# Local attention: normalised queries, one power for both norms, maxima per bank and another order of the engines' work

## The chip, the cores and the metric

The kernel runs on one core of a Trainium2 chip. A core has five engines that work side by side, each with its own queue in order: TensorE (PE: matrix products and transposes, into PSUM), VectorE (DVE), ScalarE (ACT), GpSimd (POOL) and SyncE (SP), which issues the DMA transfers. They wait for one another by semaphores. The metric is the device time of one execution in microseconds (us).

## The reference

The input x is 8 sequences of 1024 tokens with 128 channels. First x = x + layernorm(attention(layernorm(x))) with causal single-head attention. Then x = x + layernorm(F(layernorm(x))), where F has two layers, each with 8-head local attention and a gated feed-forward net. The local attention of a layer is:

```
h = shift_token(x); q, k, v = split(h @ wqkv)            # 8 heads of 64
q = q / |q| * q_scale;  k = k / |k| * k_scale            # norm over the head's 64
q, k = rotary_xpos(q, k)                                 # rotation and scale by position
sim = (8 q) k^T over a window of 64 and the 64 tokens before it, masked causally
x = x + (softmax(sim) @ v) @ wo
```

The rotation and its scale depend on the position alone, and a norm is one number per token and head. So the division by the norm can stand ahead of the rotation, behind it, or in the scores.

## The kernel before

After the first attention the 8192 tokens are 64 tiles of 128 tokens. For each of the two layers there is a **token loop** over the tiles (local attention), and then a loop over 16 groups of four tiles (feed-forward). All weights and x stay in SBUF. The token loop is a software pipeline written out by hand: on each engine a function slot(t) lists the steps of several neighbouring tiles in the order in which the engine takes them, and semaphores that count tiles tie the engines together. Banks of PSUM are single: 0 and 1 hold q and k of a tile, 2 v, 3 and 4 the scores of the even and odd heads, 5 and 2 the turned probabilities, 5 the turned q, 6 the turned h and then the turned k, 7 the outputs.

A tile t passes through these steps (line numbers are those of the profile):

- SyncE loads the shifted h with four transfers (shifted, L270 to L273). TensorE turns it (xt, L1116), ScalarE copies it as the high part (h_evac, L538), VectorE forms the low part (h_low, L845).
- TensorE projects q, k and v in three passes each (qkv, L1027 to L1029). ScalarE squares q and k (square, L545) and copies v (v_evac, L555). SyncE copies v's two halves for this tile and the next (v_shift, L281 and L285).
- VectorE multiplies q and k with the position tables (rotate, L861) and sums the squares by head (sumsq, L851 and L853). GpSimd adds the rotated halves (L415), raises the sums of k to the power -1/2 (8 columns, L432), multiplies k (L438) and raises the sums of q (rq, L443). The q that is turned is not normalised.
- TensorE turns q and k (turn_q L1138, turn_k L1148), ScalarE copies them (q_evac L568, k_evac L573). TensorE forms the scores on top of the mask (wscores, L1190 and L1199).
- VectorE takes the negative row maximum of all eight heads (rowmax, L869) and multiplies it with rq (exp_bias, L878). ScalarE takes eight exponentials exp(rq * s + bias) with their sums (exps, L562), four per bank. VectorE divides by the sums (probs_norm, L885 and L887).
- TensorE turns the probabilities (turn_probs, L1159), ScalarE copies them (pt_evac, L577), TensorE multiplies them with v (values, L1176), ScalarE copies (ot_evac, L581), TensorE projects (project, L1205), VectorE adds to x (residual, L894).

In slot t of the order before, TensorE takes xt and q, k of tile t + 2, v and the turned q and k of tile t + 1, the scores of tile t, values of tile t - 1 and the projection of tile t - 2. At a layer's end VectorE takes the statistics of the first feed-forward group (group_stats, L653) ahead of the last tile's maximum; their data are loaded behind the last tile's v_shift.

## Time and profile before

| What | Value |
|---|---|
| Median of three runs | 1710.78 us (1709.39 to 1711.22) |
| Profiled execution | 1708.29 us, span 1706.5 us |
| TensorE busy | 1456.2 us, 85% of the span |
| VectorE busy | 1326.6 us, 78% |
| ScalarE busy | 1309.3 us, 77% |
| GpSimd busy | 1045.9 us, 61% |
| Mean granted TensorE clock | 0.971 of full speed |

The span runs from the first to the last instruction. Busy shares are means over stages that differ: the first attention takes about the first 250 us, the first layer's token loop lies between 261 and 838 us, its feed-forward groups follow, and then the second layer. An instruction's listed length contains latency that overlaps with its successor, so the distance from start to start is often a little less than the length; where a successor waits for the result, it is a little more.

### The profile page before, as it was taken

The numbers are of one execution on the slowest core, as the hardware profiler recorded it, in microseconds if no ns is written. First come the engines' busy times: TensorE is split into PE (matmuls) and PEld (weight loads), VectorE is DVE, ScalarE is ACT, GpSimd is POOL, SyncE is SP. The second block draws the span as 40 slices with busy tenths as digits, with TensorE's granted clock in tenths as the row PEclk, the third lists the DMA queues.
The fourth block names the chain that finished last, engine by engine and source line by source line (L and its number), as shares of the span: only waits on it lengthen the run. The fifth ranks groups of instructions, "written<-read, shape, count | busy, mean of one in ns | idle before, by whom it ended". The sixth has DMA issues, their size and how long they took to land.

```text
span 1706.5 us, 43870 instructions
## 1 busy us (share of the span) xinstructions
PE 1456.2 (85%) x15904; PEld 1194.9 (70%) x15904; DVE 1326.6 (78%) x3189; ACT 1309.3 (77%) x3797; POOL 1045.9 (61%) x1038
## 2 busy tenths in 40 slices
PE   6999976888888888888699878888888888878990
PEld 3767654777777777777588767777777777757880
DVE  4777766888888888888477788888888888866776
ACT  4676744999999999999544389999999999974445
POOL 4343447777777777777211377777777777751116
PEclk9999997999999999999899999999999999999995
DMA  5000001111111111111112111111111111111113
GB/s 156 2 1 1 1 5 34 37 40 40 40 39 38 40 41 40 41 40 39 38 35 63 29 32 40 41 40 41 40 40 40 41 39 39 40 43 32 37 48 99
DMA packets 126933, 67.23 MB, mean 39 GB/s; under 512 B 89941, under 2 KB 109825, under 8 KB 126721
## 3 DMA queue, kind: packets, MB, share of 16 engines
q1 hardware_dynamic: 126720, 64.42, 16.3%
q8 instruction: 130, 2.13, 0.5%
q14 instruction: 83, 0.67, 0.1%
HBM read 10.10 MB, written 4.19 MB: 8 GB/s over the span
## 4 chain that ended last, share of the span: by engine, by line
PE 53%; ACT 38%; issue 4%; POOL 2%; DVE 2%; ACTq 0%; POOLq 0%; DVEq 0%
ACT region L562 25%; PE PS L1159 9%; ACT region L545 8%; PE PS L1199 7%; PE PS L1276 5%; PE PS L1027 5%; PE PS L1029 5%; PE PS L1028 5%; PE PS L1092 4%; ACT region L568 4%; PE PS L1065 4%; PE PS L1190 3%; PE PS L1080 2%; PE PS L1048 2%; PE PS L1116 1%
## 5 line engine op out<-in xcount | busy, mean ns | idle before, releaser
L562 ACT ACTIVATE region<-PS,wbias,rq 128x128 f32<-128x128 f32 x1024 | 457.7, 475 | 11.7 <-DVE wbias L878 11.7
L415 POOL TENSOR_TENSOR region<-region 128x512 f32<-128x512 f32 x256 | 326.1, 1274 | 125.0 <-DVE region L861 125.0
L861 DVE TENSOR_TENSOR region<-PS,tab 128x1024 f32<-128x1024 f32 x256 | 312.5, 1221 | 72.8 <-ACT region L545 72.5
L432 POOL TENSOR_TENSOR rk<-ss,half_neg 128x8 f32<-128x8 f32 x128 | 211.2, 1650 | 122.4 <-DVE ss L853 122.0
L562 ACT ACTIVATION_READ_ACCUMULATOR region<-PS,wbias,rq 128x1 f32 x1024 | 227.7, 222 | 0.0
L1176 PE MATMUL PS<-region 128*64 128x64 f32 x4096 | 149.1, 226 | 89.3 <-DVE ys L894 89.3
L1159 PE MATMUL PS<-ident,region 128*128 128x128 f32 x1024 | 167.1, 287 | 64.9 <-ACT region L568 64.9
L1176 PEld LDWEIGHTS PS<-region 128*64 128x64 f32 x4096 | 135.0, 139 | 115.8 <-issue 115.8
L443 POOL TENSOR_TENSOR rq<-ss,half_neg 128x8 f32<-128x8 f32 x128 | 209.6, 1637 | 0.0
L1027 PE MATMUL PS<-w_qkv_hi,hT_hi 128*128 128x512 f32 x384 | 176.0, 458 | 11.5 <-DVE hT_lo L845 9.8
L545 ACT ACTIVATE region<-PS 128x512 f32<-128x512 f32 x256 | 154.6, 604 | 39.7 <-PE PS L1029 39.5
L887 DVE TENSOR_TENSOR region<-region,PS 128x512 f32<-128x512 f32 x256 | 175.8, 687 | 8.9
L869 DVE TENSOR_REDUCE wnegmax<-PS 128x8 f32<-128x1024 f32 x128 | 156.7, 1224 | 32.2 <-PE PS L1199 32.2
L1159 PEld LDWEIGHTS PS<-ident,region 128*128 128x128 f32 x1024 | 109.6, 142 | 101.1 <-issue 100.7
L577 ACT ACTIVATE region<-PS 128x512 f32<-128x512 f32 x256 | 155.5, 608 | 15.5 <-PE PS L1159 9.1
L620 ACT ACTIVATE region<-PS,b 128x512 f32<-128x512 f32 (+1 forms) x96 | 66.0, 687 | 128.3 <-PE PS L1029 128.3
L851 DVE TENSOR_REDUCE ss<-region 128x16 f32<-128x1024 f32 x128 | 155.0, 1211 | 0.0
L1029 PE MATMUL PS<-w_qkv_hi,hT_lo 128*128 128x512 f32 x384 | 153.4, 399 | 0.0
L1028 PE MATMUL PS<-w_qkv_lo,hT_hi 128*128 128x512 f32 x384 | 152.2, 396 | 0.0
L1205 PEld LDWEIGHTS PS<-w_o,region 128*128 128x128 f32 x1024 | 134.9, 193 | 15.3 <-ACT region L581 4.6
L374 POOL TENSOR_TENSOR frs<-fmv,eps 128x4 f32<-128x4 f32 x32 | 6.4, 201 | 221.3 <-DVE fmv L657 221.3
L438 POOL TENSOR_TENSOR region<-region,rk 128x512 f32<-128x512 f32 x128 | 133.7, 1045 | 10.1
(127 smaller groups left out, 3424.3 us busy)
## 6 DMA issues: line engine op xcount, KB each, us to landing
region<-region SPq DMA_DIRECT2D x254, 128.0 KB, 2.3
xs<-in_L_attn_x SPq DMA_DIRECT2D x8, 512.0 KB, 4.0
region<-ys SPq DMA_DIRECT2D x128, 32.0 KB, 1.9
region<-ys SPq DMA_DIRECT2D x32, 128.0 KB
out<-region SPq DMA_DIRECT2D x8, 512.0 KB, 3.2
region<-ys SPq DMA_DIRECT2D x128, 28.0 KB, 1.8
region<-ys SPq DMA_DIRECT2D x32, 112.0 KB
w_qkv<-in_L_ffn_wqkv SPq DMA_DIRECT2D x3, 768.0 KB, 4.4
```

The lines of the kernel that those rows point to most:

```text
L415: return pool.tensor_tensor(halves(rsum[:, s * INNER:(s + 1) * INNER]), halves(terms[:, s, 0, :]), halves(terms[:, s, 1, :])[:, :, ::-1, : ...
L432: pool.tensor_tensor(rk[:], ss[:, u, HEADS:], half_neg[:, 0:HEADS], ALU.pow).then_inc(S["rk_ok"], 1)
L443: pool.tensor_tensor(rq[:, u, :], ss[:, u, 0:HEADS], half_neg[:, 0:HEADS], ALU.pow).then_inc(S["rq_ok"], 1)
L545: A(sq[:, s * INNER:(s + 1) * INNER], bank(s), ACT.Square).then_inc(S["k_sq" if s else "q_sq"], 1)
L562: last = A(wprob[:, r, g, :], bank(3 + r, P, g * P), ACT.Exp, bias=wbias[:, h:h + 1], scale=rq[:, u, h:h + 1], accum_out=wrowsum[:, u, 4 * ...
L861: V.tensor_tensor(terms[:, s].rearrange("p a (h d) -> p a h d", d=DH), bank(s).rearrange("p (h d) -> p h d", d=DH).unsqueeze(1).broadcast_ ...
L887: V.tensor_tensor(wprob[:, r], wprob[:, r], wrinv.unsqueeze(2).broadcast_to([P, 4, P]), ALU.mult).then_inc(S["pn_ok"], 1)
L1027: mm(o, a_hi, b_hi, start=True, stop=False)
L1028: mm(o, a_hi, b_lo, start=False, stop=False)
L1029: return mm(o, a_lo, b_hi, start=False, stop=True)
L1159: last = tr(bank(turned[r], P, g * P), wprob[:, r, g, :], ident[:])
L1176: last = mm(bank(7, P, g * P)[rows, q], keys, wpT[:, r, g, q], start=True, stop=True)
```

## The change

The diff is below, cut to its core. In words:

- GpSimd raises all 16 sums of a tile (q and k) to the power -1/2 in one instruction, into one buffer rr. The two additions are functions of their own, that of q a tile later.
- VectorE multiplies the added q with its inverse norms (q_normed, into a new buffer q_nrm), and TensorE turns q_nrm. The scores are then those of normalised queries.
- The row maximum is taken per bank (four heads each), as the bias itself; exp_bias is gone, and the exponentials have no scale operand. The exponentials of a bank wait for that bank's maximum alone.
- SyncE's v_shift is split into values_own(t) and values_on(t - 1), and the loads ahead start one tile earlier.
- Some waits differ, since buffers are shared differently: h_evac waits for the v projection of two tiles ahead, square for the reduction rather than its floor, sumsq for the power of two tiles ahead.
- Each engine's slot(t) is written anew, over six neighbouring tiles; the loops run to TILES + 2.

The new orders of one slot t are:

```
TensorE: project(t-3)  xt(t+2)  qkv(t,v)  turn_q(t)  values(t-2)  qkv(t+2,k)  qkv(t+2,q)  turn_probs(t-1,0)  wscores(t)  turn_k(t+1)  turn_probs(t-1,1)
ScalarE: pt_evac(t-2,0)  k_evac(t)  pt_evac(t-2,1)  exps(t-1,0)  h_evac(t+2)  exps(t-1,1)  q_evac(t)  square(t+2,k)  v_evac(t)  square(t+2,q)  ot_evac(t-2)
VectorE: rotate(t,q)  h_low(t+1)  probs_norm(t-2,0)  probs_norm(t-2,1)  rotate(t+1,k)  sumsq(t+1)  rowmax(t-1,0)  q_normed(t)  rowmax(t-1,1)  residual(t-3)
GpSimd:  q_added(t-1)  k_added(t)  inverse_norms(t)  k_normed(t)
SyncE:   ahead(t+2)  values_on(t-1)  values_own(t)
```

VectorE takes group_stats(0) at the end of its slot 63 and group_norm(0) in its slot 65, behind the last probs_norm; the feed-forward weights are split at the end of slot 1 (before: of slot 0).

```diff
-        rk = sb("rk", [P, HEADS])
-        rq = sb("rq", [P, 2, HEADS])
+        rr = sb("rr", [P, 2 * HEADS])
+        q_nrm = part(INNER)
...
-            def v_shift(l, t, k, last=False):
...
+            def values_own(l, t):
+                k, u = t % 4, t % 2
+                sp.wait_ge(S["v_ok"], l * TILES + t + 1)
+                sp.dma_start(wvs[u * WINDOW:(u + 1) * WINDOW, u, :], wv[0:WINDOW, k, :]).then_inc(S[f"vs_hi{u}"], DMA)
+            def values_on(l, t):
+                k, u = t % 4, t % 2
+                sp.wait_ge(S["v_ok"], l * TILES + t + 1)
+                if t:
+                    sp.wait_ge(S["o_ps"], l * TILES + t)
+                sp.dma_start(wvs[u * WINDOW:(u + 1) * WINDOW, 1 - u, :], wv[WINDOW:P, k, :]).then_inc(S[f"vs_lo{u}"], DMA)
...
                 ahead(0)
+                ahead(1)
                 for t in range(TILES):
-                    ahead(t + 1)
-                    v_shift(l, t, t % 4, last=t == TILES - 1)
+                    ahead(t + 2)
+                    if t:
+                        values_on(l, t - 1)
+                    values_own(l, t)
...
-                def norms(t):
...
+                def q_added(t):
...
+                    pool.wait_ge(S["q_rot"], G + 1)
                     if G:
-                        pool.wait_ge(S["q_turned"], G)
+                        pool.wait_ge(S["q_ok"], G)
                     rotated(0).then_inc(S["q_sum"], 1)
+                def k_added(t):
+                    G = l * TILES + t
                     pool.wait_ge(S["k_rot"], G + 1)
                     if G:
                         pool.wait_ge(S["k_ok"], G)
                     rotated(1).then_inc(S["k_sum"], 1)
+                def inverse_norms(t):
+                    G = l * TILES + t
+                    pool.wait_ge(S["ss_ok"], G + 1)
+                    if G:
+                        pool.wait_ge(S["q_ok"], G)
+                    pool.tensor_tensor(rr[:], ss[:, t % 2, :], half_neg[:], ALU.pow).then_inc(S["rr_ok"], 1)
+                def k_normed(t):
+                    G = l * TILES + t
+                    pool.wait_ge(S["rr_ok"], G + 1)
+                    pool.wait_ge(S["k_sum"], G + 1)
                     if G:
                         pool.wait_ge(S["k_turned"], G)
...
-                                       rk[:].unsqueeze(2).broadcast_to([P, HEADS, DH]), ALU.mult).then_inc(S["k_ok"], 1)
+                                       rr[:, HEADS:].unsqueeze(2).broadcast_to([P, HEADS, DH]), ALU.mult).then_inc(S["k_ok"], 1)
...
+                for t in range(TILES + 1):
+                    if t >= 1:
+                        q_added(t - 1)
+                    if t < TILES:
+                        k_added(t)
+                        inverse_norms(t)
+                        k_normed(t)
...
                 def h_evac(t):
                     act.wait_ge(S["xt_ps"], l * TILES + t + 1)
+                    if t >= 2:
+                        act.wait_ge(S["v_ps"], l * TILES + t - 1)
...
                 def square(t, s):
-                        act.wait_ge(S["ss_ok"], G)
+                        act.wait_ge(S["ss_sum"], G)
...
                 def exps(t, r):
-                    act.wait_ge(S["nm_ok"], G + 1)
+                    act.wait_ge(S["mx_ok"], 2 * G + r + 1)
-                        last = A(wprob[:, r, g, :], bank(3 + r, P, g * P), ACT.Exp, bias=wbias[:, h:h + 1], scale=rq[:, u, h:h + 1],
+                        last = A(wprob[:, r, g, :], bank(3 + r, P, g * P), ACT.Exp, bias=wnegmax[:, h:h + 1],
                                  accum_out=wrowsum[:, u, 4 * r + g:4 * r + g + 1])
...
                 def sumsq(t):
+                    if G >= 2:
+                        dve.wait_ge(S["rr_ok"], G - 1)
...
+                def q_normed(t):
+                    G = l * TILES + t
+                    dve.wait_ge(S["rr_ok"], G + 1)
+                    dve.wait_ge(S["q_sum"], G + 1)
+                    if G:
+                        dve.wait_ge(S["q_turned"], G)
+                    V.tensor_tensor(q_nrm.rearrange("p (h d) -> p h d", d=DH), rsum[:, 0:INNER].rearrange("p (h d) -> p h d", d=DH),
+                                    rr[:, 0:HEADS].unsqueeze(2).broadcast_to([P, HEADS, DH]), ALU.mult).then_inc(S["q_ok"], 1)
-                def rowmax(t):
...
-                def exp_bias(t):
...
+                def rowmax(t, r):
+                    dve.wait_ge(S["sc_ps"], l * TILES + t + 1)
+                    V.tensor_reduce(wnegmax[:].rearrange("p (g r) -> p r g", r=2)[:, r, :],
+                                    bank(3 + r).rearrange("p (g c) -> p g c", c=P),
                                     AX.X, ALU.max, negate=True).then_inc(S["mx_ok"], 1)
...
                 def turn_q(t):
-                    pe.wait_ge(S["q_sum"], G + 1)
+                    pe.wait_ge(S["q_ok"], G + 1)
-                        last = tr(bank(5, P, c * P), rsum[:, c * P:(c + 1) * P], ident[:])
+                        last = tr(bank(5, P, c * P), q_nrm[:, c * P:(c + 1) * P], ident[:])
...
```

## Rows read from the trace of the kernel before

**Rows 1.** Chain of waits, 600 to 650 us: shares by line.

```profile
by line: ACT region L562 40.0%; PE PS L1159 13.4%; ACT region L545 13.0%; PE PS L1199 8.9%; ACT region L568 6.0%; issue 4.6%; PE PS L1190 4.1%; PE PS L1029 3.0%; PE PS L1028 2.8%; PE PS L1027 2.3%; PE PS L1116 2.0%; ACTq L544 0.2%
```

**Rows 2.** Busy time by engine, first layer's token loop: stretch, length, each engine.

```profile
300.00:842.00 542.00, 468.25 (x6295) 394.51 (x6295) 439.58 (x748) 488.22 (x1539) 409.12 (x302) 0.99 0.18 40
```

**Rows 3.** Timeline of VectorE, one tile: start, length, instruction, idle before.

```profile
607.25 0.28 DVE L845 TENSOR_TENSOR hT_lo<-PS,hT_hi 128x128 fp32r<-128x128 f32 x1
607.78 1.23 DVE L869 TENSOR_REDUCE wnegmax<-PS 128x8 f32<-128x1024 f32 x1 [0.25 <-PE PS L1199]
609.04 0.17 DVE L878 TENSOR_TENSOR wbias<-wnegmax,rq 128x8 f32<-128x8 f32 x1
609.71 1.23 DVE L861 TENSOR_TENSOR region<-PS,tab 128x1024 f32<-128x1024 f32 x1 [0.51 <-ACT region L545]
611.47 0.19 DVE L885 RECIPROCAL PS<-wrowsum 128x4 f32<-128x4 f32 x1 [0.53 <-ACT region L562]
611.69 0.69 DVE L887 TENSOR_TENSOR region<-region,PS 128x512 f32<-128x512 f32 x1
612.30 0.28 DVE L894 TENSOR_TENSOR ys<-ys,PS 128x128 f32<-128x128 f32 x1
612.50 1.22 DVE L861 TENSOR_TENSOR region<-PS,tab 128x1024 f32<-128x1024 f32 x1
...
614.55 1.21 DVE L851 TENSOR_REDUCE ss<-region 128x16 f32<-128x1024 f32 x1
...
615.88 0.28 DVE L845 TENSOR_TENSOR hT_lo<-PS,hT_hi 128x128 fp32r<-128x128 f32 x1
```

**Rows 4.** Timeline of ScalarE, exponentials of the token loop.

```profile
603.17 0.48 ACT L562 ACTIVATE region<-PS,wbias,rq 128x128 f32<-128x128 f32 x1
603.51 0.23 ACT L562 ACTIVATION_READ_ACCUMULATOR region<-PS,wbias,rq 128x1 f32 x1
603.60 0.49 ACT L562 ACTIVATE region<-PS,wbias,rq 128x128 f32<-128x128 f32 x1
```

**Rows 5.** Timeline of ScalarE, first attention: an exponential with bias alone.

```profile
25.89 0.37 ACT L494 ACTIVATE region<-PS,negmax 128x128 f32<-128x128 f32 x1 [2.02 <-DVE negmax L714]
26.15 0.19 ACT L494 ACTIVATION_READ_ACCUMULATOR region<-PS,negmax 128x1 f32 x1
```

**Rows 6.** Groups by line and shape: count, busy us, mean ns, idle before.

```profile
L714 DVE TENSOR_REDUCE negmax<-PS 128x1 f32<-128x512 f32 x8 | 5.4, 678 | 0.6 <-PE PS L1067 0.6
...
L399 POOL TENSOR_TENSOR rstd<-rstd,half_neg 128x3 f32<-128x3 f32 x66 | 56.2, 851 | 5.2
...
L376 POOL TENSOR_TENSOR frs<-frs,half_neg 128x4 f32<-128x4 f32 x32 | 32.2, 1008 | 2.5
...
L432 POOL TENSOR_TENSOR rk<-ss,half_neg 128x8 f32<-128x8 f32 x128 | 211.2, 1650 | 122.4 <-DVE ss L853 122.0
...
L415 POOL TENSOR_TENSOR region<-region 128x512 f32<-128x512 f32 x256 | 326.1, 1274 | 125.0 <-DVE region L861 125.0
...
L438 POOL TENSOR_TENSOR region<-region,rk 128x512 f32<-128x512 f32 x128 | 133.7, 1045 | 10.1
```

**Rows 7.** DMA issues: count, size, us to landing (shifts of v).

```profile
region<-region SPq DMA_DIRECT2D x254, 128.0 KB, 2.3
```

**Rows 8.** Timeline, first layer's start: h_low, the square behind it, its rotation.

```profile
276.54 0.28 DVE L845 TENSOR_TENSOR hT_lo<-PS,hT_hi 128x128 fp32r<-128x128 f32 x1
...
278.04 0.60 ACT L545 ACTIVATE region<-PS 128x512 f32<-128x512 f32 x1 [1.41 <-PE PS L1029]
...
278.67 1.22 DVE L861 TENSOR_TENSOR region<-PS,tab 128x1024 f32<-128x1024 f32 x1
```

**Rows 9.** Timeline of VectorE, first layer's end: the feed-forward's first load.

```profile
826.60 0.29 DVE L653 BATCH_NORM_STATS2 fst<-region 128x6 f32<-128x128 f32 x1 [5.90 <-issue]
```

**Rows 10.** Timeline, end of the kernel: two sums of SBUF tensors.

```profile
1693.69 0.99 POOL L465 TENSOR_TENSOR region<-region,xs 128x384 f32<-128x384 f32 x1
1693.71 1.66 DVE L1020 TENSOR_TENSOR region<-region,xs 128x640 f32<-128x640 f32 x1 [1.08 <-ACT region L636]
```

More of the change, by code:

```diff
@@ L132, in build_program @@
         ss = sb("ss", [P, 2, 2 * HEADS])
-        rk = sb("rk", [P, HEADS])
-        rq = sb("rq", [P, 2, HEADS])
+        rr = sb("rr", [P, 2 * HEADS])
+        q_nrm = part(INNER)
         wnegmax = sb("wnegmax", [P, HEADS])
-        wbias = sb("wbias", [P, HEADS])
         wrowsum = sb("wrowsum", [P, 2, HEADS])
@@ L894, in residual, with here @@
                     V.tensor_tensor(yt, yt, bank(7, DIM), ALU.add).then_inc(S["updated"], 1)
+                def here(t):
+                    return 0 <= t < TILES
                 def slot(t):
-                    new, cur = t + 2 < TILES, t >= 0
-                    if new:
-                        h_low(t + 2)
-                    if cur:
-                        rowmax(t)
-                        exp_bias(t)
-                    if new:
-                        rotate(t + 2, 0)
-                    if cur:
-                        probs_norm(t, 0)
-                    if t >= 2:
-                        residual(t - 2)
-                    if new:
-                        rotate(t + 2, 1)
-                    if cur:
-                        probs_norm(t, 1)
-                    if new:
-                        sumsq(t + 2)
-                for t in range(-2, TILES - 1):
-                    slot(t)
-                    if t == 0:
+                    if here(t):
+                        rotate(t, 0)
+                    if here(t + 1):
+                        h_low(t + 1)
+                    if here(t - 2):
+                        probs_norm(t - 2, 0)
+                        probs_norm(t - 2, 1)
+                    if t == TILES + 1:
+                        group_norm(0, 0)
+                    if here(t + 1):
+                        rotate(t + 1, 1)
+                        sumsq(t + 1)
+                    if here(t - 1):
+                        rowmax(t - 1, 0)
+                    if here(t):
+                        q_normed(t)
+                    if here(t - 1):
+                        rowmax(t - 1, 1)
+                    if here(t - 3):
+                        residual(t - 3)
+                    if t == 1:
                         ff_weights()
+                    if t == TILES - 1:
+                        group_stats(0, 0)
                 def group_stats(g, gu):
@@ L934, in group_low @@
                     V.tensor_tensor(hcT_lo[:], hcT, hcT_hi[:].bitcast(f32), ALU.subtract).then_inc(S["c_lo"], 1)
-                group_stats(0, 0)
-                slot(TILES - 1)
-                residual(TILES - 2)
-                group_norm(0, 0)
+                for t in range(-1, TILES + 2):
+                    slot(t)
                 V.memset(hid_tail[64:P], 1.0).then_inc(S["ones"], 1)
@@ L1206, in project, with here @@
                     last.then_inc(S["wo_ps"], 1)
+                def here(t):
+                    return 0 <= t < TILES
                 def slot(t):
-                    new, nxt, cur = t + 2 < TILES, 0 <= t + 1 < TILES, t >= 0
-                    if new:
+                    if here(t - 3):
+                        project(t - 3)
+                    if here(t + 2):
                         xt(t + 2)
@@ L1214, in slot @@
                             pe.wait_ge(S["stream"], 2 * l + 1)
-                    if cur:
+                    if here(t):
+                        qkv(t, 2)
+                        turn_q(t)
+                    if here(t - 2):
+                        values(t - 2)
+                    if here(t + 2):
+                        qkv(t + 2, 1)
+                        qkv(t + 2, 0)
+                    if here(t - 1):
+                        turn_probs(t - 1, 0)
+                    if here(t):
                         wscores(t)
-                    if t >= 1:
+                    if here(t + 1):
+                        turn_k(t + 1)
+                    if here(t - 1):
                         turn_probs(t - 1, 1)
-                    if new:
-                        qkv(t + 2, 0)
-                        qkv(t + 2, 1)
-                    if nxt:
-                        turn_q(t + 1)
-                        qkv(t + 1, 2)
-                    if t >= 2:
-                        project(t - 2)
-                    if nxt:
-                        turn_k(t + 1)
-                    if t >= 1:
-                        values(t - 1)
-                    if cur:
-                        turn_probs(t, 0)
-                for t in range(-2, TILES - 1):
+                for t in range(-2, TILES + 2):
                     slot(t)
@@ L1243, in turn_h @@
                     last.then_inc(S["c_t_ps"], 1)
-                slot(TILES - 1)
-                turn_probs(TILES - 1, 1)
-                project(TILES - 2)
-                values(TILES - 1)
                 pe.wait_ge(S["v_ok"], (l + 1) * TILES)
```

73 lines of the change are left out of this document (26 added, 47 removed).

## The prediction

> **What bounds the kernel now.** I read four views. First the chain of waits over a stretch of the token loop (the 128 local-attention tiles, 64 in each of two layers): the exponentials of L562 hold 40% of it, the other ScalarE lines 19%, TensorE most of the rest and VectorE nothing [rows 1]. Second, the busy time by engine over the first layer's loop: per tile of 8.63 us (the period is the distance of the two h_low rows, 607.25 and 615.88 [rows 3]) ScalarE is busy 488.22/542 = 90%, 7.77 us; TensorE 86%, 7.45; VectorE 81%, 7.0; GpSimd 75%, 6.5 [rows 2]. No engine is full: the loop is a ring that passes through ScalarE and TensorE in turn. Third, VectorE's timeline of one tile: three waits, 0.25 + 0.51 + 0.53 = 1.29 us, so 7.34 us from start to start [rows 3]. Fourth, ScalarE's timeline of the exponentials: one every 0.43 us, of which the accumulator read is 0.09 [rows 4].
>
> There are some 62 full periods in a layer, 124 in all, so 0.1 us per tile is worth 12.4 us. That is the scale for everything below.
>
> **ScalarE.** The exponential loses its per-row scale (rq) and keeps a per-row bias. The first attention has this very form, exp of 128x128 with a bias column alone: its accumulator read follows 0.26 us after it (25.89 to 26.15) [rows 5], against 0.34 in the loop (603.17 to 603.51) [rows 4]. With the same 0.09 to the next one, an exponential comes every 0.35 us instead of 0.43, eight of them 2.80 instead of 3.48. I take 0.69 us per tile off; the ends are 0 (if the start-to-start time is held by the read) and 0.9 (the difference of the durations, 0.48 and 0.37, times eight) [rows 4, 5]. The seven evacuations and squares are the same in number. Load: 7.77 - 0.69 = 7.1 us.
>
> **VectorE.** Removed: the 1024-wide maximum (1.26 start to start) and the bias product (0.17) [rows 3]. Added: two 512-wide maxima, whose row is 678 ns [rows 6], and the query normalisation, a 512-wide product, nearest to the probability product of L887, 687 ns, 0.61 start to start [rows 3]. An independent successor starts about 0.08 before the end (687 to 0.61), so I take 0.60 + 0.60 + 0.61. The new order of one tile from the first maximum is: maximum 0.60, query product 0.61, maximum 0.60, residual 0.20, rotation of q 1.22, h_low 0.28, two times reciprocal and product 0.83 = 1.66, rotation of k 1.22, sum of squares with its floor 1.33 (614.55 to 615.88) [rows 3]. Sum 7.72 us. If the three new ones don't overlap with what follows, 7.96.
>
> **GpSimd.** Two powers of 8 columns become one of 16. The rows for 3, 4 and 8 columns are 851, 1008 and 1650 ns [rows 6]: 0.16 us per column and 0.37 fixed, so 16 columns take 0.37 + 16 x 0.16 = 2.9 us. Upper end 3.3, two of 8; lower end 1.65, if the width were free. The line through three rows fits better than either, so 2.9. With two additions of 1.27 and the product of 1.05 [rows 6] GpSimd has 6.5 us per tile.
>
> **TensorE** does the same transposes and products: 7.45 us. **SyncE** issues the same six transfers per tile. The half of v for the next tile (values_on) moves behind the four loads of h for tile t+4, which wait for xt of tile t+2, and waits as before for values of the tile ahead. Its own reader, values, stands two slots behind, over 10 us, and the h loads are read two slots later too, so the move costs nothing; if that cover were gone, one such transfer, 2.3 us to landing [rows 7], would show as TensorE idle ahead of L1176.
>
> **The added waits.** The power waits for the query product of the tile ahead, since rr is one buffer; behind it on GpSimd are the k product and both additions, and TensorE's turned keys wait for the first of these. The query product waits for the power and the sum of q; behind it on VectorE are the second maximum and the residual. h_evac waits for the v projection of two tiles ahead; behind it is the second bank of exponentials. The floor of the sum of squares waits for a power two tiles old, which is long done. The walk below puts times on the first three.
>
> **The ring that is left.** So VectorE has most to do, 7.72 us, and I walk its order with the new waits, time 0 at the start of the first exponentials. First bank 0 to 1.40, h_evac to 1.6, second bank to about 3.1. VectorE: query product, second maximum, residual, rotation of q, h_low at 2.5, probability products 2.8 to 4.4 (the second needs 3.1: no wait). Then the rotation of k, which needs ScalarE's square of k, which needs the k projection, which needs this h_low. From the start of an h_low to the start of the square that hung on it is 276.54 to 278.04 = 1.50 us, with ScalarE waiting for it all the while; the square takes 0.60 and the rotation that reads its bank starts 0.03 behind its end [rows 8], so 2.13, where VectorE's own work in between is 0.28 + 1.66 = 1.94. VectorE waits 0.19. Period: 7.72 + 0.19 = 7.91 us. Beside it: scores of the next tile start behind the second probability product at 4.7 and end at 6.1, the maximum takes them at 7.2, 1.1 late; the turned keys need the k product at 4.6 (power 0.6 to 3.5) and are asked for at 5.9; the sum of q stands at 5.8 and its product is due at 7.8; the v projection ends some 0.2 ahead of h_evac; ScalarE, held a little by the turned keys, reaches the next exponentials at 7.6, against 7.91. What is late next is therefore ScalarE, by 0.3 us, and TensorE, which is busy 94% of the period.
>
> **The sum.** 124 x (8.63 - 7.91) = 89 us off. Filling: ahead of the first scores stand now a power of 16 (+1.25), an addition (1.27) and the query product (0.69), while the maximum is halved: some +3 us a layer. Emptying: VectorE still stands idle for the first feed-forward load (5.90 us [rows 9]), now behind the maxima of tile 62 instead of ahead of that of tile 63, and the last tiles run without rotations; I put it at 2 us a layer less, bounds -4 to +4. 1708.3 (profiled execution: span 1706.5 and 1.8 around it) - 89 + 6 - 4 = 1621; the median of the runs shown is 2.5 above the profiled one: **1624 us**.
>
> **A contention that speaks against it.** Near the end a GpSimd sum of two SBUF tensors starts at 1693.69 and takes 0.99; a VectorE sum of two SBUF tensors starts 0.02 later and takes 1.66, and if it began its own work when GpSimd ended, at 1694.68, that took 0.69 of the 1.66: it stood until GpSimd was through [rows 10]. The query product is of this kind (both inputs in SBUF; the probability product has one in PSUM). GpSimd's only work that can meet it is the addition of k, since its power waits for the product itself. That addition starts when k is rotated and takes 1.27; VectorE needs 1.33 + 0.60 = 1.93 to get to the product. Margin 0.6. The Trainium skill, "SBUF — State Buffer", section "Who interferes with whom", has the rule: a VectorE instruction with two SBUF inputs contends with a GpSimd instruction that reads SBUF, and the loser blocks for the whole instruction. The trace agrees, by the 0.97 us that this sum stood there.
>
> **Rivals.**
> 1. GpSimd's ring. With that lock the circle is product, power, k product, addition of q, addition of k, product: 0.69 + 2.9 + 1.05 + 2.55 + some 0.5 of handing over = 7.7, just under 7.91. For it: the margin is only 0.2, and the power is extrapolated; at 3.3 to 3.6 the circle is 8.1 to 8.4. Against: the power's rows lie on a line. Mean 8.3: 124 x 0.33 = 41 off, 1708.3 - 41 + 4 + 2.5 = 1674 us.
> 2. The exponentials don't get cheaper: the change doesn't do what its words say of the scale. Then the circle exponentials 3.66, q evacuation 0.48, square 0.60, rotation 1.22, squares summed 1.33, maximum 0.68 and 0.08 of handing over closes at 8.05: 72 off, 1641. Against: a row of the same form.
> 3. The link over TensorE is hidden and VectorE runs without a wait: 7.72, 113 off, 1600. Against: 0.19 us must come from somewhere, and TensorE has little slack.
> 4. Slower: one power of 16 costs far more than two of 8. GpSimd's own sum, power + 3.6 + 0.2, passes 8.63 from a power of 4.8 us (with the lock in the circle from 3.9); each 0.1 us above costs 12.4 us; at 0.26 us per column it would be 4.5, a circle of 9.3, and 1790 us. For it: only that no row has 16 columns. Against: three rows on a line.
>
> **How the numbers follow.** Forecast 0.55; rival 1 0.19; rival 2 0.08; rival 3 0.10; slower 0.05; no change, if small misses of all kinds eat 0.7 us a tile, 0.03. Around the forecast the three products' overlap (7.72 to 7.96 of VectorE's sum) and the edges give 1605 to 1650. The range reaches down to rival 3 and up through rivals 2 and 1: 1595 to 1678. A measurement of this kernel can tell 0.2%, 3.4 us, from no change; only the last two cases reach it: faster 0.91, same 0.03, slower 0.06.
>
> **What would show it.** Right: the distance of two h_low rows near 7.9; exponentials 0.35 apart; VectorE idle some 0.2 per tile and nearly all of it ahead of the rotation of k; the power near 2.9; GpSimd idle ahead of its power behind the query product. Rival 1: the query product longer than 0.8 us. Rival 2: exponentials still 0.43 apart. Rival 4: a power above 4. The prediction is wrong if the period is above 8.3, or if an idle time of ScalarE or TensorE that I have put beside VectorE's chain stands on it.

## The result and the profile after

The changed kernel takes **1625.18 us** (median of four runs, 1623.86 to 1625.98) against 1710.11 us for the kernel before (four runs, 1709.39 to 1711.22). The ratio is 0.950, 95% interval 0.9486 to 0.9519. The forecast was 1624 us. The profiled execution took 1624.95 us, with a span of 1622.9 us.

The chain of waits over the same stretch as [rows 1], shares by line:

```profile
by line: issue 23.0%; DVE wnegmax L896 19.0%; DVE ss L870 17.1%; DVE region L880 14.4%; ACT region L559 7.3%; PE PS L1049 6.0%; PE PS L1051 2.9%; DVE region L891 2.9%; PE PS L1050 2.8%; DVE ys L914 2.7%; DVE hT_lo L862 2.5%; DVE ss L872 0.9
```

Here the exponentials (40% before) are gone and VectorE's maxima (L896), sums of squares (L870) and rotations (L880) hold half of it. The 23% of "issue" is time for which this view names no cause. Busy time by engine in the first layer's token loop (stretch, length, then PE, PEld, DVE, ACT, POOL, the granted clock, DMA), the answer to [rows 2]:

```profile
300.00:770.00 470.00, 454.85 (x6091) 379.43 (x6081) 456.87 (x777) 429.90 (x1496) 383.11 (x238) 1.00 0.19 43
```

VectorE is busy 97% (81% before), TensorE 97%, ScalarE 91%, GpSimd 82%. VectorE's timeline of one tile, the answer to [rows 3]:

```profile
603.95 0.28 DVE L862 TENSOR_TENSOR hT_lo<-PS,hT_hi 128x128 fp32r<-128x128 f32 x1
604.15 0.17 DVE L905 RECIPROCAL PS<-wrowsum 128x4 f32<-128x4 f32 x1
...
604.96 0.18 DVE L905 RECIPROCAL PS<-wrowsum 128x4 f32<-128x4 f32 x1
605.18 0.69 DVE L907 TENSOR_TENSOR region<-region,PS 128x512 f32<-128x512 f32 x1
605.98 1.23 DVE L880 TENSOR_TENSOR region<-PS,tab 128x1024 f32<-128x1024 f32 x1
607.12 1.21 DVE L870 TENSOR_REDUCE ss<-region 128x16 f32<-128x1024 f32 x1
608.37 0.42 DVE L872 TENSOR_SCALAR ss<-ss 128x16 f32<-128x16 f32 x1
608.70 0.68 DVE L896 TENSOR_REDUCE wnegmax<-PS 128x4 f32<-128x512 f32 x1
609.30 0.67 DVE L891 TENSOR_TENSOR region<-region,rr 128x512 f32<-128x512 f32 x1
609.90 0.68 DVE L896 TENSOR_REDUCE wnegmax<-PS 128x4 f32<-128x512 f32 x1
...
610.69 1.21 DVE L880 TENSOR_TENSOR region<-PS,tab 128x1024 f32<-128x1024 f32 x1
611.83 0.28 DVE L862 TENSOR_TENSOR hT_lo<-PS,hT_hi 128x128 fp32r<-128x128 f32 x1
```

The period is 611.83 - 603.95 = 7.88 us; over 52 tiles (312.37 to 722.14) it is 7.880. The line to look at is 608.37: the floor of the sums, a maximum with a constant on 16 columns, takes 0.42 us. The small operation on 8 columns in [rows 3] takes 0.17. GpSimd in the same tile:

```profile
602.25 2.91 POOL L441 TENSOR_TENSOR rr<-ss,half_neg 128x16 f32<-128x16 f32 x1 [1.37 <-DVE region L891]
605.24 1.04 POOL L449 TENSOR_TENSOR region<-region,rr 128x512 f32<-128x512 f32 x1
606.24 2.51 POOL L419 TENSOR_TENSOR region<-region 128x512 f32<-128x512 f32 x2
610.12 2.91 POOL L441 TENSOR_TENSOR rr<-ss,half_neg 128x16 f32<-128x16 f32 x1 [1.37 <-DVE region L891]
```

The two additions end at 606.24 + 2.51 = 608.75 and the floor at 608.79. ScalarE's exponentials, the answer to [rows 4], and the groups of both operations that the prediction had to extrapolate or transfer:

```profile
601.54 0.37 ACT L576 ACTIVATE region<-PS,wnegmax 128x128 f32<-128x128 f32 x1
601.81 0.19 ACT L576 ACTIVATION_READ_ACCUMULATOR region<-PS,wnegmax 128x1 f32 x1
601.90 0.36 ACT L576 ACTIVATE region<-PS,wnegmax 128x128 f32<-128x128 f32 x1
```

```profile
L441 POOL TENSOR_TENSOR rr<-ss,half_neg 128x16 f32<-128x16 f32 x128 | 372.6, 2911 | 172.3 <-DVE region L891 172.0
L576 ACT ACTIVATE region<-PS,wnegmax 128x128 f32<-128x128 f32 x1024 | 365.2, 383 | 16.3 <-DVE wnegmax L896 2.7
```

One exponential every 0.35 us, a power of 2.91 us, and GpSimd idle 172 us ahead of its power, waiting for the query product.

### The profile page after: what moved, and what is told of

The parts are those of the page before. It is cut to its first block, busy times and chain, and to the rows that moved or that the text cites. A ratio compares the mean times of both kernels' runs of the same rounds, so it can differ in the third digit from the quotient of the medians.

```text
span 1622.9 us, 44245 instructions
## 1 busy us (share of the span) xinstructions
PE 1463.7 (90%) x15904; PEld 1189.2 (73%) x15904; DVE 1386.8 (85%) x3317; ACT 1216.4 (75%) x3797; POOL 998.7 (62%) x910
## 4 chain that ended last, share of the span: by engine, by line
PE 39%; DVE 35%; issue 16%; ACT 7%; POOL 2%; DMA 0%; ACTq 0%; POOLq 0%; SPq 0%; DVEq 0%
DVE wnegmax L896 10%; DVE ss L870 9%; DVE region L880 9%; PE PS L1049 7%; PE PS L1296 5%; PE PS L1051 5%; PE PS L1050 5%; ACT region L559 5%; PE PS L1114 5%; PE PS L1087 4%; PE PS L1102 2%; PE PS L1070 2%; DVE region L891 2%; DVE hT_lo L862 2%; DVE ys L914 2%
## 5 line engine op out<-in xcount | busy, mean ns | idle before, releaser
L441 POOL TENSOR_TENSOR rr<-ss,half_neg 128x16 f32<-128x16 f32 x128 | 372.6, 2911 | 172.3 <-DVE region L891 172.0
L576 ACT ACTIVATE region<-PS,wnegmax 128x128 f32<-128x128 f32 x1024 | 365.2, 383 | 16.3 <-DVE wnegmax L896 2.7
L880 DVE TENSOR_TENSOR region<-PS,tab 128x1024 f32<-128x1024 f32 x256 | 312.0, 1219 | 29.1 <-ACT region L559 15.3
L576 ACT ACTIVATION_READ_ACCUMULATOR region<-PS,wnegmax 128x1 f32 x1024 | 226.9, 222 | 0.0
L896 DVE TENSOR_REDUCE wnegmax<-PS 128x4 f32<-128x512 f32 x256 | 173.6, 679 | 8.8 <-PE PS L1221 8.8
L1181 PE MATMUL PS<-ident,region 128*128 128x128 f32 x1024 | 156.3, 276 | 19.9 <-DVE region L907 18.1
L870 DVE TENSOR_REDUCE ss<-region 128x16 f32<-128x1024 f32 x128 | 154.8, 1209 | 0.3
L1181 PEld LDWEIGHTS PS<-ident,region 128*128 128x128 f32 x1024 | 124.8, 142 | 38.4 <-DVE region L907 21.0
L1227 PE MATMUL PS<-w_o,region 128*128 128x128 f32 x1024 | 137.0, 277 | 4.2 <-ACT region L595 4.2
L449 POOL TENSOR_TENSOR region<-region,rr 128x512 f32<-128x512 f32 x128 | 133.6, 1044 | 10.0
L1221 PE MATMUL PS<-region 64*64 64x128 f32 x4096 | 135.5, 272 | 0.0
```

Source lines behind the costliest of these rows:

```text
L441: pool.tensor_tensor(rr[:], ss[:, t % 2, :], half_neg[:], ALU.pow).then_inc(S["rr_ok"], 1)
L576: last = A(wprob[:, r, g, :], bank(3 + r, P, g * P), ACT.Exp, bias=wnegmax[:, h:h + 1], accum_out=wrowsum[:, u, 4 * r + g:4 * r + g + 1])
L870: V.tensor_reduce(ss[:, t % 2, :], sq.rearrange("p (h d) -> p h d", d=DH), AX.X, ALU.add).then_inc(S["ss_sum"], 1)
L880: V.tensor_tensor(terms[:, s].rearrange("p a (h d) -> p a h d", d=DH), bank(s).rearrange("p (h d) -> p h d", d=DH).unsqueeze(1).broadcast_ ...
L896: V.tensor_reduce(wnegmax[:].rearrange("p (g r) -> p r g", r=2)[:, r, :], bank(3 + r).rearrange("p (g c) -> p g c", c=P), AX.X, ALU.max, n ...
L1181: last = tr(bank(turned[r], P, g * P), wprob[:, r, g, :], ident[:])
```

## The experiments

All runs: three rounds beside the kernel before, ratios to that. Shares of a period are turned into time with the 124 full periods of the prediction.

**Question 1: what are the cheaper exponentials worth, and what the order?**

The scale operand back, with a column of ones:

```diff
-  last = A(wprob[:, r, g, :], bank(3 + r, P, g * P), ACT.Exp, bias=wnegmax[:, h:h + 1],
+  last = A(wprob[:, r, g, :], bank(3 + r, P, g * P), ACT.Exp, bias=wnegmax[:, h:h + 1], scale=one_col[:, 0:1],
```

> The changed kernel with a scale operand in the exponentials again, a column of ones, so that each has the form of before (bias column and scale column). Theory A: an exponential comes every 0.43 us again; the q evacuation and the square of k start 0.7 later behind the exponentials, the square of k had 0.4 of that to spare, so the rotation of k comes about 0.3 later; period 8.15 to 8.2, time 1625 + 124 x 0.3 = 1662. Theory B: all of the gain is the new order, ScalarE has room: time 1625 to 1630. Theory C: all of the gain is the cheaper exponentials: back to 1700 or more.

Measured: 1648.57 us, 0.9644 (0.9629 to 0.9658). The mean exponential is 467 ns against 383, and the period 8.06 us (600.84 to 608.90). The chain of waits of 600 to 650 us has them back in front:

```profile
by line: ACT region L578 41.4%; issue 21.4%; DVE ss L872 17.1%; DVE wnegmax L898 9.7%; ACT region L561 7.8%; ACT hT_hi L554 2.0%; DVE ss L874 0.9%; DVE region L882 0.8%; ACTq L570 0.5%; ACTq L569 0.2%
```

So the operand costs 84 ns of each exponential, although it multiplies by one. Eight of them are 0.67 us per tile, but the period grows by 0.18 only (the expectation had 0.3, and so 13 us too much): without the operand another ring closes at 7.88.

The kernel before with only the scale taken out (this leaves out the division of q by its norm: bias and exponentials take the scores as they are):

```diff
-  last = A(wprob[:, r, g, :], bank(3 + r, P, g * P), ACT.Exp, bias=wbias[:, h:h + 1], scale=rq[:, u, h:h + 1],
+  last = A(wprob[:, r, g, :], bank(3 + r, P, g * P), ACT.Exp, bias=wnegmax[:, h:h + 1],
```

> The kernel before with its exponentials without the scale operand, and with the row maximum as bias; everything else stays, the bias product included. It leaves the division of q by its norm out of the scores. Theory A: in the order of before all eight exponentials lie on the circle (40% of its chain of waits), so 0.69 us per tile come off until VectorE's waits are used up, about 0.6: period 8.0, time 1710 - 74 = 1636. Theory B: the gain is the order's, and the exponentials alone bring less than 20 us: above 1690.

Measured: 1618.48 us, 0.9466 (0.9452 to 0.948); period 7.90. That is 18 us below the expectation. One edit of one operand, in the old order, is worth as much as the whole change. Of VectorE's three waits in [rows 3], the one for the square stays at 0.51, the one for the exponentials shrinks from 0.53 to 0.17, and the one for the scores, 0.25, is gone (the maximum starts at 602.06, as the h_low ahead of it ends):

```profile
603.99 1.23 DVE L861 TENSOR_TENSOR region<-PS,tab 128x1024 f32<-128x1024 f32 x1 [0.51 <-ACT region L545]
605.39 0.19 DVE L885 RECIPROCAL PS<-wrowsum 128x4 f32<-128x4 f32 x1 [0.17 <-ACT region L562]
```

But this kernel doesn't normalise q. The whole change but the new order does: one power, the query product, maxima per bank, no scale, with each engine's old order and the query product behind the rotation of q. Of its diff only VectorE's order is shown:

```diff
                     if cur:
-                        rowmax(t)
-                        exp_bias(t)
+                        rowmax(t, 0)
+                        rowmax(t, 1)
                     if new:
                         rotate(t + 2, 0)
+                    if 0 <= t + 1 < TILES:
+                        q_normed(t + 1)
```

> The change without its order: the kernel before in its old order, with one power of 16 columns, the q product on VectorE behind the rotation of q, maxima per bank as the bias and exponentials without scale. Theory A: the cheaper exponentials need normalised queries, and these need the new order: in the old one TensorE turns q in the same slot in which the power of 2.9 and the product have to be done, so it waits some 2 us there, of which its later waits give back 1; the period comes to 8.8 to 9.3 and the time to 1730 to 1790, slower than before. Theory B: the order is worth little and the gain is the cheaper exponentials': 1620 to 1640.

Measured: 2036.86 us, 1.1895 (1.1856 to 1.1933). The sign was right, the size far too small: two periods are 12.1 and 10.6 us, and the mean is 8.63 + (2036.9 - 1711.4)/124 = 11.3. The group of the turned queries on TensorE, and two tiles of the query product (L871) with GpSimd's k product (L439):

```profile
L1140 PE MATMUL PS<-ident,region 128*128 128x128 f32 x512 | 99.1, 325 | 314.0 <-DVE region L871 314.0
```

```profile
607.15 0.99 DVE L871 TENSOR_TENSOR region<-region,rr 128x512 f32<-128x512 f32 x1
...
618.86 1.41 DVE L871 TENSOR_TENSOR region<-region,rr 128x512 f32<-128x512 f32 x1
```

```profile
606.55 1.04 POOL L439 TENSOR_TENSOR region<-region,rr 128x512 f32<-128x512 f32 x1
...
618.68 1.04 POOL L439 TENSOR_TENSOR region<-region,rr 128x512 f32<-128x512 f32 x1
```

TensorE waits 314 us for the query product, 2.45 us a tile. The other thing to see is the product's length, 1.41 us where it takes 0.67 in the changed kernel: started 0.18 behind a k product that ends at 619.72, it ends 0.55 after that. Behind the waits TensorE is also slower: its mean granted clock over 300 to 820 us is 0.90 (1.00 before), and after the idle 2.21 us ahead of 608.19 it stands at 0.50 (1.2 GHz) from 608.2 to 610.4, where a matmul of L1030 takes 0.63 us; at 604.66, at 1.00 (2.4 GHz), it took 0.39. How the lost time divides between the wait and the clock this run does not tell. So the price of a query that must be normalised before it is turned is a longer way from rotation to TensorE, and the new order is what hides it. The gain comes from the exponentials; the order makes it affordable, as far as this one placement of the product in the old order shows.

**Question 2: does the link h_low, projection, square set the period?** TensorE projects q ahead of k, which puts the square of k later:

```diff
-                        qkv(t + 2, 1)
                         qkv(t + 2, 0)
+                        qkv(t + 2, 1)
```

> The changed kernel with the projection of q ahead of that of k on TensorE in each slot; ScalarE still squares k first. Theory A: the link h_low, projection of k, square of k, rotation of k is on the circle, with VectorE waiting 0.19 us for it; the second projection ends 0.69 us later than the first, so the period grows by 0.69 to 8.57, and the time by 85 us to 1710. Theory B: VectorE's own work sets the period and the link has room: less than 20 us more.

Measured: 1689.46 us, 0.9887 (0.987 to 0.9903), period 8.38.

```profile
605.14 1.23 DVE L880 TENSOR_TENSOR region<-PS,tab 128x1024 f32<-128x1024 f32 x1 [0.81 <-ACT region L559]
...
607.53 0.23 DVE L872 TENSOR_SCALAR ss<-ss 128x16 f32<-128x16 f32 x1
```

The delay shows as 0.81 us of VectorE idle ahead of the rotation of k. In the changed kernel the same gap, from the end of the product at 605.18 + 0.69 = 605.87 to the rotation at 605.98, is 0.11, so 0.70 came on top, the 0.69 that was expected. The period grew by 0.50 only, since the floor fell from 0.42 to 0.23 us. A wait ahead of the floor is partly paid by the floor, so the floor's extra time is not VectorE's own: it ends at a moment that another engine sets. The link alone does not set the period either, or the whole 0.70 would show.

**Question 3: what holds the floor?** My theory: GpSimd's additions, which read and write SBUF as the floor does, hold it until they are through. The rival: it is VectorE's own wait for the reduction ahead of it. First the floor moved behind the first maximum:

```diff
-                    dve.wait_ge(S["ss_sum"], G + 1)
+
+                def floored(t):
+                    dve.wait_ge(S["ss_sum"], l * TILES + t + 1)
                     V.tensor_scalar(ss[:, t % 2, :], ss[:, t % 2, :], NORM_MIN2, None, ALU.max).then_inc(S["ss_ok"], 1)
...
                         rowmax(t - 1, 0)
+                    if here(t + 1):
+                        floored(t + 1)
```

> The changed kernel with one step moved: the floor of the sum of squares (one VectorE instruction of 16 columns) stands behind the first row maximum instead of ahead of it. Theory A: in the changed kernel the floor takes 0.43 us instead of 0.17 because GpSimd is in an addition that reads SBUF until 608.75 and the floor ends at 608.79; the circle runs through VectorE, so those 0.25 us are on it. Moved, the floor finds GpSimd idle (it then waits for the query product) and takes 0.17 again; the first maximum comes 0.25 earlier, ScalarE reaches the next exponentials 0.2 earlier than now needed, so the period falls from 7.88 to about 7.67 and the time by 124 x 0.21 = 26 us, to 1599. Theory B: the circle runs through TensorE and ScalarE and VectorE only looks full; then the time stays within 4 us of 1625 and VectorE's idle time grows by 0.25 per tile.

Measured: **1578.8 us**, 0.9235 (0.9221 to 0.9249), 20 us under the expectation. VectorE, then GpSimd, then busy time by engine, 300 to 740 us:

```profile
607.60 1.21 DVE L870 TENSOR_REDUCE ss<-region 128x16 f32<-128x1024 f32 x1
608.73 0.68 DVE L898 TENSOR_REDUCE wnegmax<-PS 128x4 f32<-128x512 f32 x1
609.32 0.16 DVE L874 TENSOR_SCALAR ss<-ss 128x16 f32<-128x16 f32 x1
609.40 0.68 DVE L893 TENSOR_TENSOR region<-region,rr 128x512 f32<-128x512 f32 x1
```

```profile
606.73 2.52 POOL L419 TENSOR_TENSOR region<-region 128x512 f32<-128x512 f32 x2
```

```profile
300.00:740.00 440.00, 440.00 (x6001) 372.79 (x5990) 429.25 (x765) 416.55 (x1471) 377.09 (x235) 1.00 0.20 46
```

The floor takes 0.16 us; the additions are through at 609.25, 0.07 ahead of it. Reduction to maximum is 1.13 us, where reduction, floor and maximum took 1.58 before; the move also saves 0.12, since the floor began 1.25 behind the reduction it waits for and the maximum begins 1.13 behind it. With the 0.08 from floor to product now in the period, the saving is 0.38 us: 7.50, so 124 x 0.38 = 47 us. TensorE is now listed as busy in all of the stretch; what sets the 7.50 was not tested.

This run removes both causes, so by itself it doesn't tell them apart. The next does: the sums in PSUM, the floor at its old place (VectorE then waits for its rotation to have read the bank).

```diff
-                    V.tensor_reduce(ss[:, t % 2, :], sq.rearrange("p (h d) -> p h d", d=DH), AX.X, ALU.add).then_inc(S["ss_sum"], 1)
+                    raw = bank(1, 2 * HEADS)
+                    dve.wait_ge(S["k_rot"], G + 1)
+                    V.tensor_reduce(raw, sq.rearrange("p (h d) -> p h d", d=DH), AX.X, ALU.add).then_inc(S["ss_sum"], 1)
                     dve.wait_ge(S["ss_sum"], G + 1)
-                    V.tensor_scalar(ss[:, t % 2, :], ss[:, t % 2, :], NORM_MIN2, None, ALU.max).then_inc(S["ss_ok"], 1)
+                    V.tensor_scalar(ss[:, t % 2, :], raw, NORM_MIN2, None, ALU.max).then_inc(S["ss_ok"], 1)
```

> The changed kernel with the sums of squares written to PSUM (the bank of k, free by then) and the floor reading them there, at its old place; the sum first waits for the rotation that read this bank. Theory A: the floor's 0.43 us are a wait for GpSimd at SBUF; with its input in PSUM it takes about 0.2, although GpSimd's addition still runs. The first maximum comes 0.25 earlier, the added wait costs about 0.08: period 7.70, time 1625 - 22 = 1603. Theory B: the floor is long for another reason (the wait for the sum just ahead of it): it stays at 0.43 and the time at 1625 to 1635.

Measured: 1624.13 us, 0.9494 (0.948 to 0.9509): no gain.

```profile
606.02 1.22 DVE L882 TENSOR_TENSOR region<-PS,tab 128x1024 f32<-128x1024 f32 x1
607.38 1.23 DVE L872 TENSOR_REDUCE PS<-region 128x16 f32<-128x1024 f32 x1
608.65 0.17 DVE L874 TENSOR_SCALAR ss<-PS 128x16 f32<-128x16 f32 x1
```

```profile
606.28 2.53 POOL L419 TENSOR_TENSOR region<-region 128x512 f32<-128x512 f32 x2
```

The floor starts and takes its 0.17 us while the additions run to 608.81. It waits for its reduction as before, so that wait is not what made it 0.42 long. That it ran beside the additions this tile hardly shows, as they have only 0.16 us left when it starts: a floor held as before would have ended some 0.02 later. Early in each layer they have more left:

```profile
282.89 0.17 DVE L874 TENSOR_SCALAR ss<-PS 128x16 f32<-128x16 f32 x1
```

```profile
280.76 2.50 POOL L419 TENSOR_TENSOR region<-region 128x512 f32<-128x512 f32 x2
```

Here the floor is through at 283.06 and the additions at 283.26; in the second layer, at 941.01, they have 0.25 left and the floor again takes 0.17. In the changed kernel, with its source in SBUF, a floor that started 0.29 ahead of the additions' end (275.49) took 0.32. So where its source lies decides whether it is held, on the evidence of these two tiles. The time missed because the added wait costs 0.22 (rotation to reduction 1.36 us, 1.14 before), about what the floor gave back.

Then the other side: GpSimd's work made longer by splitting the power, with the floor at its old place.

```diff
-                    pool.tensor_tensor(rr[:], ss[:, t % 2, :], half_neg[:], ALU.pow).then_inc(S["rr_ok"], 1)
+                    pool.tensor_tensor(rr[:, HEADS:], ss[:, t % 2, HEADS:], half_neg[:, 0:HEADS], ALU.pow).then_inc(S["rk_ok"], 1)
+                    pool.tensor_tensor(rr[:, 0:HEADS], ss[:, t % 2, 0:HEADS], half_neg[:, 0:HEADS], ALU.pow).then_inc(S["rr_ok"], 1)
```

> The changed kernel with the power of 16 columns cut into two of 8, k first, both behind the same waits: about 0.38 us more on GpSimd per tile (2 x 1.65 against 2.91) and nothing else. GpSimd stands idle 1.37 us per tile in the changed kernel, waiting for the query product. Theory A: it is on the circle all the same: q product, power, k product, both additions, then the floor on VectorE, which can't run before the addition of k is through, then the first maximum, then the q product again; 2.91 + 1.0 + 2.5 + 0.6 + 0.67 and some 0.2 of handing over = 7.88, the measured period. Then 0.38 more make the period 8.26 and the time 1625 + 47 = 1672. Theory B: the 1.37 us of idle time are slack, the circle runs through VectorE and the projection of k: 1625, within 4 us.

Measured: 1672.87 us, 0.9779 (0.9763 to 0.9796), theory A to 1 us.

```profile
607.17 0.82 DVE L874 TENSOR_SCALAR ss<-ss 128x16 f32<-128x16 f32 x1
```

```profile
605.44 2.51 POOL L419 TENSOR_TENSOR region<-region 128x512 f32<-128x512 f32 x2
609.32 1.65 POOL L441 TENSOR_TENSOR rr<-ss,half_neg 128x8 f32<-128x8 f32 x1 [1.37 <-DVE region L893]
```

GpSimd has 0.38 us more to do, still idles its 1.37 us per tile, and the period is 8.27, longer by 0.39. The floor is 0.82 long and ends at 607.99, 0.04 behind the additions (607.95). This is the ring of the changed kernel: query product, power, k product, two additions, floor, maximum, query product. GpSimd sets the period with 1.37 us of idle time in each tile, because its idle time is part of the ring.

The two edits together (the floor moved as in the first diff of this question, the power split as in the last) ask how near the moved floor stands to the additions:

> The floor moved behind the first row maximum, and the power of 16 columns split into two of 8, so that GpSimd's work per tile grows by about 0.38 us (2 x 1.65 in place of 2.91). In the floor run GpSimd idles 0.99 us of each tile and its additions end at 609.25, 0.07 us ahead of the floor at 609.32. If a GpSimd operation of two SBUF inputs holds off a VectorE operation that reads and writes SBUF alone, the additions now end at 609.63 and floor and product wait for them: the ring product, powers, k product, additions, floor is about 0.84 + 3.28 + 1.0 + 2.5 + 0.15 = 7.8 us, 0.28 more than 7.50, and the time is about 1579 + 124 x 0.28 = 1614 us, with GpSimd still idle about 0.9 us per tile. Without such a lock GpSimd's idle time takes the 0.38 us in: period 7.50, 1579 us.

Measured: 1599.14 us, 0.9354 (0.934 to 0.9367), between both, period 7.69 (601.00 to 608.69).

```profile
608.69 0.33 DVE L876 TENSOR_SCALAR ss<-ss 128x16 f32<-128x16 f32 x1
608.94 0.68 DVE L895 TENSOR_TENSOR region<-region,rr 128x512 f32<-128x512 f32 x1
```

```profile
606.48 2.51 POOL L419 TENSOR_TENSOR region<-region 128x512 f32<-128x512 f32 x2
609.76 1.65 POOL L441 TENSOR_TENSOR rr<-ss,half_neg 128x8 f32<-128x8 f32 x1 [0.77 <-DVE region L895]
```

The floor is stretched again and ends 0.03 behind the additions (608.99), so the ring closes even here, and the 0.07 us of margin in the version with the moved floor is all there is. The ring was put at 7.77 and is 7.69: its last step was put at 0.15 and is -0.05, as the product starts that much ahead of the additions' end by the profile, while the two powers took 0.11 more.

**Question 4: the end of a layer.** The statistics for the feed-forward, for whose data VectorE stands idle, one slot later:

```diff
-                    if t == TILES - 1:
+                    if t == TILES:
                         group_stats(0, 0)
```

> The changed kernel with the statistics of the first feed-forward group one VectorE slot later (end of slot 64 instead of 63). In the changed kernel VectorE stands there 7.93 us for a load, with tile 62's probabilities queued behind, which the last tile's scores wait for. Theory A: that wait is on the way of the layer's end; moved, some 7 us per layer go, 14 in all: 1611. Theory B: the load is what is late, and the feed-forward part waits for it anyway: within 4 us of 1625.

Measured: 1609.84 us, 0.9413 (0.9398 to 0.9429). Together with the moved floor:

> The floor of the sums moved behind the second maximum's predecessor (the first row maximum) and the layer's statistics taken at the end of slot 64, both edits together. If they act at different places (the floor on each of 124 periods, the statistics once per layer at the turn), their gains add: 1579 - 15 = 1564 us, period 7.50, idle ahead of the statistics gone as in the statistics run alone. If the end of the layer in the floor run is paced by something else (TensorE, which is busy in all of its steady periods), the second gain is smaller: 1572 to 1579.

Measured: **1562.85 us**, 0.914 (0.9124 to 0.9155): the gains add. Ahead of the statistics, the changed kernel and then this one:

```profile
782.74 0.29 DVE L670 BATCH_NORM_STATS2 fst<-region 128x6 f32<-128x128 f32 x1 [7.93 <-issue]
```

```profile
761.34 0.29 DVE L670 BATCH_NORM_STATS2 fst<-region 128x6 f32<-128x128 f32 x1 [1.92 <-issue]
```

The wait fell by 6.0 us in the first layer (in the second from 7.97 to 1.42), and the time by 15 to 16 in all. The remainder is only in part explained. With the statistics alone moved, the first layer's feed-forward begins 6.7 us earlier (its first L958 at 792.34 against 799.06) and its last group 8.1 earlier (905.13 against 913.19). There TensorE's granted clock is 1.00 (2.4 GHz) over the feed-forward's first matmuls, 794.5 to 798.0, where the changed kernel has 0.50 (1.2 GHz) from 801.5 to 803.9; the idle time of TensorE that ends just ahead of 785 us is 3.53 us against 8.06. For the last version this can't be followed: its profiled execution took 1568.09 us, 5 more than its median. This version beats both kernels, 147 us under the kernel before.

## Why the prediction came out near, step by step

**Held.** Cheaper exponentials: pitch 0.35 us as transferred from [rows 5]. Taking the operand out gave the size of the whole gain in the old order; putting it back into the changed kernel cost 23 of the 85 us, as its period of 7.88 hides the rest. (The Trainium skill, "ScalarE: Activation LUTs", section "What ACT_TABLE_LOAD costs", gives about 93 ns for each operand of 128x1. The means 475 and 383 ns, 92 apart, agree; with a column of ones it was 84.) The power on the line through [rows 6]: 2.91. The query product and the half maximum, 0.67 and 0.68. The link wait ahead of the rotation of k: by the timeline 605.98 - 605.18 - 0.61 = 0.19, as put; both its ends are 0.1 shorter than the prediction had them.

**Failed: what VectorE's period is made of.** Forecast 7.91, measured 7.88, but by two errors of opposite sign. The rotations stand 1.14 us ahead of their successors and not 1.22, and h_low 0.20 and not 0.28, since I took lengths where starts count: 0.24 too much. The reduction with its floor takes 1.58 from start to start and not 1.33: 0.25 too little. The small ones, 0.04 the other way, make the 0.03.

**Failed: the contention, in its place.** The prediction found in [rows 10] that a VectorE operation can stand until a GpSimd operation on SBUF is through, and asked it of the query product alone, "GpSimd's only work that can meet it". The floor, ahead of it in VectorE's order, was not asked; in [rows 3] it is a small part of the 1.33 us from reduction to h_low. It met the additions in nearly every tile. The profile before holds a warning, early in the first layer, where the floor ends at 276.63, 0.04 behind two GpSimd additions:

```profile
275.64 0.99 DVE L853 TENSOR_SCALAR ss<-ss 128x16 f32<-128x16 f32 x1
```

```profile
274.09 2.50 POOL L415 TENSOR_TENSOR region<-region 128x512 f32<-128x512 f32 x2
```

There 124 of the 128 floors meet no addition and take 0.17 or 0.18 us, so the steady tiles don't show it. (The Trainium skill, "SBUF — State Buffer", section "Who interferes with whom", counts tensor_scalar among the operations that can take the shared pair of ports, if their operands meet certain conditions, and says that reductions never do on this chip and that whoever comes first keeps the pair for the whole instruction. The runs agree: the floor takes 0.16 us alone, 0.42 and 0.82 behind additions, 0.17 beside them from PSUM; the reduction keeps its 1.21 us beside the additions.)

**Failed: which ring sets the period.** The forecast let VectorE's order set it and gave the ring through GpSimd, rival 1, 7.7 us, "just under 7.91". By GpSimd's rows that ring is: power to k product 2.99, k product 1.00, additions 2.51, from their end to the next query product 0.55 (rest of the floor, first maximum), product to power 0.82; together 7.87. So rival 1's mechanism is the one at work, through the floor and not through the query product, whose length of 0.67 fails the sign that the prediction set for it. Its sum came out 0.17 short: it put the four operations at 7.19 us and allowed 0.5 beside them; they take 7.13, and 0.74 stands beside them, 0.60 of it the first maximum between floor and product. That ring and VectorE's forecast sum lie 0.04 apart by chance, and every sign that the prediction named for being right (the period, the pitch, the idle 0.2, the power, GpSimd's wait for the product) came true in a kernel with the other ring. In the prediction's own terms VectorE without the stretched floor would have needed 7.63 (7.88 less 0.25).

**Rivals 2 to 4.** Not cheaper exponentials: false, but the circle of 8.05 us given for it is real: the run with the operand back has 8.06. The hidden link: false. A costly power: false.

**Failed: the edges.** The first exponentials start 22.2 us behind the first turned h (261.49 to 283.71); before it was 17.8 (260.79 to 278.57). That is +4.4 a layer, by the first layer, where +3 was put. From the last tile but one's exponentials to the feed-forward it is 27.0 us against 27.3, so -0.3 where -2 was put: VectorE stands 7.93 us for the load and not 5.90 [rows 9], and I had given the maxima moved ahead of that wait as a gain without asking what else ends there. Together +2.8 + 3.4 = 6.2 us. Against them stand 124 x 0.03 = 3.7 us of the period, and 2.3 of the offset of the median, put at 2.5 us above the profiled execution and found 0.2 above it. That gives 1624 + 6.2 - 3.7 - 2.3 = 1624.2, and 1625.2 was measured.

## What to carry to other kernels

An engine's idle time does not free it from suspicion: follow the ring of what it waits for and who waits for it, and try a longer operation on it; if the period grows by the same amount while the idle time stays, it sets the pace. Before VectorE work is placed beside GpSimd work, list every VectorE operation that has its data in SBUF alone, the smallest too: a floor on 16 columns set the period here, and moving it by one place in the order gave 46 us. A per-row operand of a short ScalarE operation is worth a look by itself, since taking it away (with the division of q left out) gave as much in the old order as a rewritten pipeline.

## What the runs showed of the hardware that was not expected

- A VectorE operation on 128x16 in SBUF lasts as long as the GpSimd addition that it meets: 0.16 us alone, 0.42 in the changed kernel, 0.82 with GpSimd 0.38 us longer. In all 125 tiles of the changed kernel in which the addition had 0.18 us or more left, the operation ended 0.02 to 0.04 us behind it. With PSUM as its source it took 0.17 in the two tiles in which the additions had 0.25 and 0.37 left.
- A VectorE product with both inputs in SBUF stretched from 0.67 to 1.41 us beside a GpSimd product.
- In two pairs here, a VectorE instruction that waits for the one ahead of it starts later than one that doesn't: 0.12 us behind the reduction (floor at 1.25, maximum at 1.13), and 0.22 us behind the rotation (reduction at 1.36 with the wait and its result in PSUM, at 1.14 without).
- GpSimd's power over 3, 4, 8 and 16 columns takes 0.85, 1.01, 1.65 and 2.91 us: 0.37 + 0.16 per column, straight over that width.
